# Where the mask matmuls of a causal attention stand in TensorE's order

**Profile.** The page is one execution under the profiler, slowest core; times in us unless marked ns, Lnnn a source line. Parts: engine busy times, 40 slices in busy tenths (PEclk is TensorE's granted clock), DMA queues, the critical chain, the costliest instruction groups (busy, mean ns, idle before and its releaser), DMA issues.

```text
span 1049.3 us, 30429 instructions
## 1 busy us (share of the span) xinstructions
PE 989.8 (94%) x12228; PEld 655.0 (62%) x12228; DVE 729.1 (69%) x1749; ACT 600.0 (57%) x835; POOL 332.7 (32%) x621
## 2 busy tenths in 40 slices
PE   3759799999999999999999999999999999999998
PEld 1436556757666665756766665766666575665565
DVE  3345778686877768686776868687777868666543
ACT  1324567566484747558474756748474765846444
POOL 6234362234224223323423232422422332131000
PEclk9976899999999999999999999999999999999999
DMA  5114041303121130402122040312113040202000
GB/s 164 31 51 111 19 110 29 111 19 99 38 73 50 46 93 19 110 29 74 50 65 73 24 115 19 94 44 70 53 41 97 20 111 13 63 12 62 12 12 11
DMA packets 68419, 61.33 MB, mean 58 GB/s; under 512 B 13109, under 2 KB 63925, under 8 KB 68149
## 3 DMA queue, kind: packets, MB, share of 16 engines
q1 hardware_dynamic: 68280, 59.39, 20.4%
HBM read 8.79 MB, written 4.19 MB: 12 GB/s over the span
## 4 chain that ended last, share of the span: by engine, by line
PE 85%; DVE 6%; ACT 5%; issue 3%; SPq 1%; DMA 0%; POOL 0%; DVEq 0%; ACTq 0%; POOLq 0%
PE psum L936 13%; PE psum L1031 11%; PE psum L1038 10%; PE psum L1050 10%; PE psum L923 6%; PE psum L907 6%; PE psum L887 5%; PE psum L874 4%; PE psum L973 3%; PE psum L991 3%; PE psum L979 3%; PE psum L1044 2%; PE psum L997 2%; PE psum L954 2%; ACT L589 2%
## 5 line engine op out<-in xcount | busy, mean ns | idle before, releaser
L695 DVE TENSOR_REDUCE nmaxS<-psum 128x8 f32<-128x1024 f32 x128 | 151.8, 1219 | 41.7 <-PE psum L887 41.4
L535 ACT ACTIVATE prob_x<-psum 77x1024 f32<-77x1024 f32 x128 | 125.3, 1017 | 54.1 <-PE psum L923 54.1
L1050 PE MATMUL psum<-xfT,lw 128*128 128x512 f32 x288 | 141.2, 609 | 1.7 <-ACT xfT L586 1.7
L535 ACT ACTIVATE prob_s<-psum 128x1024 f32<-128x1024 f32 x128 | 124.3, 1024 | 4.1 <-PE psum L887 3.9
L695 DVE TENSOR_REDUCE nmaxX<-psum 128x8 f32<-128x616 f32 x128 | 97.1, 794 | 34.0 <-PE psum L907 30.6
L1031 PE MATMUL psum<-lw,act_e 128*128 128x96 f32 x768 | 95.7, 278 | 0.0
L1031 PEld LDWEIGHTS psum<-lw,act_e 128*128 128x128 f32 x768 | 89.7, 192 | 6.1 <-issue 4.2
L856 DVE SCALAR_TENSOR_TENSOR fin<-psum,wts,fin 128x96 f32<-128x96 f32 x256 | 62.9, 309 | 35.4 <-PE psum L1031 33.2
L543 ACT ACTIVATE hx<-psum,b1e 128x512 f32<-128x512 f32 x32 | 22.0, 687 | 108.3 <-PE psum L973 108.3
L1050 PEld LDWEIGHTS psum<-xfT,lw 128*128 128x128 f32 x288 | 49.6, 189 | 45.8 <-issue 38.3
L887 PE MATMUL psum<-cw 64*64 64x256 bf16 x1024 | 77.8, 294 | 0.0
(11 more groups left out here) (164 smaller groups left out, 1973.9 us busy)
## 6 DMA issues: line engine op xcount, KB each, us to landing
stackTXq<-hiXq SPq DMA_DIRECT2D x48, 128.0 KB, 2.4
stackTSk<-hiSk SPq DMA_DIRECT2D x48, 128.0 KB, 2.5
stackTSq<-hiSq SPq DMA_DIRECT2D x48, 128.0 KB, 2.5
x_in<-x_rows SPq DMA_DIRECT2D x16, 256.0 KB, 3.1
stackTXq<-midXq SPq DMA_DIRECT2D x32, 128.0 KB, 2.4
stackTSk<-midSk SPq DMA_DIRECT2D x32, 128.0 KB, 2.8
stackTSq<-midSq SPq DMA_DIRECT2D x32, 128.0 KB, 2.4
result<-fin SPq DMA_DIRECT2D x16, 256.0 KB, 2.0
```

What stands on the lines that cost most here:

```text
L535: sc.activation(prob[stage][0:n, b % 2, u, :], src[0:n, :], ACT.Exp, scale=SCALE).then_inc(taken[stage, step], 1)
L695: dve.tensor_reduce(nmax[stage][:, b, :, 4 * u:4 * u + 4], src.rearrange("n (p c) -> n p c", p=2)[:, :, 0:4 * n] .rearrange("n p (i m) -> ...
L1050: ins = pe.matmul(dst[:, c * GT:(c + 1) * GT], w[:, c * P:(c + 1) * P], xfT[:], start=True, stop=True)
```

**Old kernel.**

| | before |
|---|---|
| median of 3 runs | 1053.54 us (1049.32 to 1053.57) |
| profiled execution, its own time | 1051.16 us |
| its span in the profile | 1049.3 us |
| TensorE matmul (PE) busy | 989.8 us, 94% of the span |
| VectorE (DVE) busy | 729.1 us, 69% |
| ScalarE (ACT) busy | 600.0 us, 57% |
| GpSimd (POOL) busy | 332.7 us, 32% |
| TensorE's share of the chain of work that ended last | 85% |
| score matmuls of S, line 907 and line 923 | 51.3 us and 50.7 us, 1,024 matmuls each |
| mask matmuls, line 887 | 77.8 us, 1,024 matmuls |

**Task.**

```python
q = _rms(heads(wq), qn_w)
k = _rms(heads(wk), kn_w)
v = heads(wv)
scores = jnp.einsum('bhqd,bhkd->bhqk', q, k) * HD ** (-0.5)
causal = jnp.tril(jnp.ones((T, T), bool))
scores = jnp.where(causal[None, None], scores, -jnp.inf)
attn = jax.nn.softmax(scores, axis=-1)
```

**Modification.** In both passes of S, unit 0 of a batch now returns after its eight score matmuls without adding its mask and without telling the readers that it is made. Unit 1 adds, after its own eight score matmuls, first the mask of unit 0's banks (and tells unit 0's readers), then its own mask. The two units of a batch stand side by side in TensorE's table in both passes of S. All five tables are new. ScalarE's, VectorE's, GpSimd's and SyncE's are cut here; the steps in them are the same, in another order.

```diff
@@ -71,28 +71,28 @@
 
 ORDER = {
     "PE": """
-        S.pv.2+4@3 M.e3.out+5@2 X.s2.1.0+2@5 X.s2.1.1+2@3 S.pv.3+4@1 X.pv.0+2@0 X.s2.2.0+2@5 X.s2.2.1+2@3 X.pv.1+2@7
-        X.s2.3.0+2@0 M.e0.up+5@5 X.pv.2+2@4 X.s2.3.1+2@0 X.xnT+1@7 S.wo+4@3 X.pv.3+2@4 X.xq+1@2 M.e2.l3+5@0
-        S.s1.0.0+3@5 S.s1.0.1+3@3 M.e0.out+5@7 M.e2.out+5@6 M.e1.out+5@2 X.w1.0+2@0 S.s1.1.0+3@6 X.w1.1+2@5
-        S.s1.1.1+3@3 S.s1.2.0+3@1 S.xfT+4@0 X.w2+2@5 M.e2.l1+4@6 X.xv+1@1 S.s1.2.1+3@2 X.s1.0.0+1@6 M.e1.w1+4@4
-        S.s1.3.0+3@6 S.s1.3.1+3@1 M.e3.down+4@0 S.gate+4@7 X.s1.0.1+1@4 S.v+3@1 X.s1.1.0+1@6 S.hT+2@0 S.nmT+3@3
-        X.s1.1.1+1@1 X.s1.2.0+1@6 X.s1.2.1+1@4 S.qk.0+2@0 S.qk.1+2@2 X.s1.3.0+1@0 X.s1.3.1+1@3 M.e2.l2+4@6 X.nmT+1@4
-        M.e3.up+4@1 M.e1.w2+4@4 S.s2.0.0+3@6 S.s2.0.1+3@0 S.s2.1.0+3@2 X.xk@6 S.s2.1.1+3@4 S.pv.0+3@7 S.s2.2.0+3@0
-        S.s2.2.1+3@2 S.pv.1+3@5 S.s2.3.0+3@0 X.s2.0.0+1@2 S.tk+2@4 S.tq+2@7 X.s2.0.1+1@0 S.s2.3.1+3@5""",
+        S.tk+3@4 S.tq+3@7 S.s2.3.0+4@0 S.s2.3.1+4@5 M.e3.out+5@3 S.pv.2+4@2 X.s2.1.0+2@0 X.s2.1.1+2@3 S.pv.3+4@6
+        X.pv.0+2@7 X.s2.2.0+2@0 X.s2.2.1+2@2 X.pv.1+2@5 X.s2.3.0+2@0 X.s2.3.1+2@6 X.xnT+1@4 M.e0.up+5@2 M.e2.l3+5@0
+        S.wo+4@2 X.pv.2+2@5 X.pv.3+2@0 X.xq+1@7 M.e0.out+5@4 M.e2.out+5@3 S.s1.0.0+3@5 S.s1.0.1+3@0 M.e1.out+5@2
+        X.w1.0+2@3 X.w1.1+2@4 S.s1.1.0+3@6 S.s1.1.1+3@2 S.xfT+4@5 X.w2+2@4 X.xv+1@5 S.s1.2.0+3@0 S.s1.2.1+3@2
+        M.e2.l1+4@6 M.e1.w1+4@4 X.s1.0.0+1@0 S.s1.3.0+3@6 S.s1.3.1+3@2 M.e3.down+4@0 S.v+3@1 X.s1.0.1+1@4 S.gate+4@7
+        S.hT+2@6 X.s1.1.0+1@4 X.s1.1.1+1@0 S.nmT+3@7 X.s1.2.0+1@2 S.qk.0+2@6 X.s1.2.1+1@4 X.s1.3.0+1@0 S.qk.1+2@7
+        X.s1.3.1+1@2 M.e2.l2+4@4 X.nmT+1@1 M.e3.up+4@2 S.s2.0.0+3@6 S.s2.0.1+3@0 M.e1.w2+4@4 S.s2.1.0+3@2 S.s2.1.1+3@6
+        X.xk@4 S.pv.0+3@5 S.s2.2.0+3@0 S.s2.2.1+3@2 S.pv.1+3@7 X.s2.0.0+1@0 X.s2.0.1+1@2""",
...
@@ -908,6 +911,9 @@
                                             q[r:r + BOUND, j, b * P:(b + 1) * P], k[r:r + BOUND, j, b * keys:(b + 1) * keys],
                                             start=stage == "X" or i == 0, stop=stage == "X", skip_group_check=True)
                     if stage == "S":
+                        if u == 0:
+                            return
+                        hide(bank_of(stage, ("s1", b, 0)), "later_key").then_inc(made[stage, ("s1", b, 0)], 1)
                         ins = hide(dst, "later_key")
                 elif kind == "nmT":
                     pe.wait_ge(sems[f"{pre}_nm"], now.at(f"{pre}_nm", 2))
@@ -924,6 +930,9 @@
                                             k[r:r + ROWS, j, b * keys:(b + 1) * keys], q[r:r + ROWS, j, b * P:(b + 1) * P],
                                             start=stage == "X" or i == 0, stop=stage == "X", skip_group_check=True)
                     if stage == "S":
+                        if u == 0:
+                            return
+                        hide(bank_of(stage, ("s2", b, 0)), "later_row").then_inc(made[stage, ("s2", b, 0)], 1)
                         ins = hide(dst, "later_row")
                 elif kind == "pv":
                     if stage == "X":
```

More of the change, by code:

```diff
@@ L82 @@
+        X.xk@4 S.pv.0+3@5 S.s2.2.0+3@0 S.s2.2.1+3@2 S.pv.1+3@7 X.s2.0.0+1@0 X.s2.0.1+1@2""",
     "ACT": """
[L83 to L86, removed]
+        M.e2.l2+5 M.e3.up+5 S.s2.0.0+4 S.s2.0.1+4 S.s2.1.0+4 S.s2.1.1+4 X.hi.k+1 S.s2.2.0+4 S.s2.2.1+4 S.ge+5
@@ L87 @@
+        X.s2.0.0+2 X.s2.0.1+2 S.hi.k+3 S.hi.q+3 S.s2.3.0+4 S.s2.3.1+4 X.s2.1.0+2 X.s2.1.1+2 X.s2.2.0+2 X.s2.2.1+2
+        X.s2.3.0+2 X.s2.3.1+2 X.xnT+1 M.e0.up+5 M.e2.l3+5 S.ss+4 X.hi.q+1 X.w1.0+2 X.w1.1+2 S.xfT+4 X.xv+1 M.e2.l1+4
+        M.e1.w1+4 M.e3.down+4 S.v+3 S.hT+2 S.nmT+3 S.qk.0+2 S.qk.1+2 S.sq+2 X.nmT+1""",
     "DVE": """
-        X.w2+2 S.ln+2 X.s1.0.0+1 S.s1.2.1+3 S.s1.3.0+3 S.s1.3.1+3 S.gate+4 S.nm+3 X.s1.0.1+1 X.s1.1.0+1 X.s1.1.1+1
-        X.s1.2.0+1 X.s1.2.1+1 S.g1+4 X.s1.3.0+1 X.s1.3.1+1 X.nm+1 S.qkn+2 M.e1.w2+4 X.ln X.r.k S.pv.0+3 S.pv.1+3
@@ L90 @@
-        S.g2+4 S.r.k+2 S.pv.2+3 S.r.q+2 S.pv.3+3 X.pv.0+1 S.at+3 X.pv.1+1 M.e3.out+4 X.pv.2+1 S.wo+3 X.pv.3+1 X.at+1
-        X.r.q S.s1.0.0+2 S.s1.0.1+2 M.e0.out+4 M.e2.out+4 M.e1.out+4 S.s1.1.0+2 S.s1.1.1+2 S.s1.2.0+2 S.fin+3""",
+        S.s1.3.0+5 S.s1.3.1+5 X.s1.0.1+3 S.nm+5 S.gate+6 X.s1.1.0+3 X.s1.1.1+3 X.s1.2.0+3 X.s1.2.1+3 X.s1.3.0+3
+        X.s1.3.1+3 X.nm+3 S.qkn+4 M.e1.w2+6 X.ln+2 S.pv.0+5 X.r.k+2 S.g1+6 S.pv.1+5 S.g2+6 S.r.k+4 M.e3.out+6 S.pv.2+5
+        S.r.q+4 S.pv.3+5 X.pv.0+3 S.at+5 X.pv.1+3 S.wo+5 X.pv.2+3 X.pv.3+3 X.at+3 X.r.q+2 M.e0.out+6 M.e2.out+6
@@ L92 @@
+        S.s1.0.0+4 M.e1.out+6 S.s1.0.1+4 S.s1.1.0+4 S.s1.1.1+4 S.fin+5 X.w2+3 S.ln+3 S.s1.2.0+4 S.s1.2.1+4 X.s1.0.0+2""",
     "POOL": """
-        S.lo.k+3 S.lo.q+3 X.lo.k+1 S.xf+4 X.lo.q+1 S.xl+3 X.xb+1 S.hn+2 X.xn""",
+        S.xl+3 S.hn+2 X.xb+1 X.xn S.lo.k+2 S.lo.q+2 S.xf+3 X.lo.k X.lo.q""",
     "SP": """
-        X.putm.q+1 M.store+5 S.nmD+3 X.load X.nmD+1 S.puth.k+2 S.puth.q+2 S.putm.k+2 S.putm.q+2 X.puth.k X.puth.q
+        M.store+5 X.putm.q+1 S.nmD+3 X.load X.nmD+1 S.puth.k+2 S.puth.q+2 S.putm.k+2 S.putm.q+2 X.puth.k X.puth.q
```

**After the run.** The kernel now needs 0.78% less time.

The kernel after the change takes 1044.04 us (median of 8 runs, 1040.92 to 1047.48), the kernel before beside it 1052.92 us: the ratio is 0.9922, with a 95% interval from 0.9905 to 0.9940. The change makes the kernel 0.8% faster, 8.9 us, where some 22 us were forecast (26 us saved, 4 us given back). The profiled execution has a span of 1041.7 us, 7.6 us less than that of before.

The account below looks back on a forecast made before the run. The prediction took TensorE to bound the kernel where the change acts. From 1052.92 us before, 26 us saved by joining and 4 us taken back for waits gave a forecast of 1031 us, within 1017 to 1046 us.

Parts of the forecast that it names:

- 26 us saved: TensorE in both passes of S: 0.20 us less for each batch and pass, 128 in all, by joining scores and masks.
- 4 us given back: Allowance against the saving, for waits from unit 0's later telling and the new order in the pipeline's filling: 4 us.
- What joining saves: TensorE, two units: sixteen scores 0.09 us less than twice 0.33; two masks in a row 0.35 instead of 0.46 us.
- TensorE bounds the kernel where the change acts: Between 500 and 550 us TensorE's matmuls are busy 49.83 of 50 us, so its savings shorten turns unless waits replace them.
- the later telling of unit 0: Unit 0's scores are told 0.35 to 0.5 us later; with VectorE a fifth free, this need not reach TensorE.
- The filling: Pipeline start, 60 to 110 us, TensorE busy only 35.96 us: a new order may move it several microseconds either way.
- The way to the other side: TensorE waits 0.35 us more for each of 128 pairs, 45 us, ending near 1072 us; slower by over 0.5%: chance 0.08.

**Why the prediction was right in direction and wrong in size.**

The forecast was 1031 us, some 22 us less than before: 26 us saved on TensorE, 4 us given back in waits. Measured were 8.9 us less. TensorE's busy time fell by 26.4 us, but its idle time grew by 18.8 us.

**The main cause of the gain is the joining of the masks, in an order that pays for it.** In the new order with each mask behind its own scores the kernel took 1058.2 us; with the masks joined, nothing else changed, it took 1044.0 us. A turn of the pipeline takes 58.97 us with joined masks and 59.96 us without, where it took 60.15 us before the change. The new order alone made the kernel slower than the 1052 us of before. It did so at its ends; from the first to the last of the 16 groups, counted at the transposition of S's row maxima, it took 873.0 us, against 874.0 us before. Joining four of the eight pairs in the old order made the kernel slower as well, 1058.1 us.

**What joining saves was right.** The prediction read from the cross-attention's rows that sixteen scores in a row cost less than twice eight, 0.57 us, and estimated 0.35 us for two masks in a row, from 256 columns at the pace of the scores; that gave 0.20 us a pair. Measured are 0.55 and 0.34 us, and so 1.12 - 0.89 = 0.23 us a pair, 29 us for the 128 pairs. The number of matmuls is the same; what went away is TensorE's change from one form of matmul to another. The Trainium skill, "TensorEngine Tiling (Array Packing)", section Key Properties, says that a change of tiling mode, unlike a change of tile, drains TensorE. The trace is in keeping with this, though no run shows the drain itself: alone, four masks hold the engine for 0.23 us, and four more behind them for 0.34 - 0.23 = 0.11 us.

**The step that failed is the 4 us taken back for waits**, with the sentences that TensorE bounds the kernel where the change acts (it does, but for one stretch of pass s2) and that the later telling of unit 0 need not reach TensorE because a fifth of VectorE's time is free. Of the 29 us, 7.6 us of the span are left: some 22 us were given back. Two things were mis-sized.

- Inside the turns 0.85 us of the 8 * 0.23 = 1.84 us is given back. The prediction looked at VectorE, whose wait for masks fell from 41.4 to 11.1 us. The wait came through ScalarE and the PSUM banks: TensorE reaches the next pair of banks sooner and finds ScalarE still at the exponential of the unit that stands in them. TensorE is idle for 0.32 and 0.50 us a turn there, 12.4 us in the whole trace, where the kernel before waited 0.6 us at these scores. ScalarE is busy for only 58% of the span, but from the first scores of pass s2 to the transposes behind the cross-attention's first batch it sets the pace: TensorE takes 9.16 us for this stretch with the masks joined and 9.18 us with those of pass s2 apart. So the three joined pairs in it bring nothing. With the masks of pass s2 apart a turn takes 59.21 us: of the net gain of 0.99 us a turn, 0.75 us come from pass s1 (the row maxima), whose reader is VectorE, and only 0.24 us from pass s2 (the exponentials), whose reader is ScalarE.
- At the two ends 1.8 and 6.6 us are lost. The prediction had named the filling as uncertain and not looked at the emptying. In the last turn the new table gives expert 0's first product a bank that holds expert 3's output until VectorE has done the gate chain; TensorE stands 5.29 us, and its next four matmuls run at the lower clock, 3.75 us in place of 1.91 us. With those products put ahead of the output in the last turn alone the kernel took 1037.8 us, and the end was as short as before, 60.0 us from the last group's maxima against 67.6 us. The 1.8 us of the filling were not tested; in the profiled runs of the other kernels it took between 111.9 and 120.4 us.

The sum of a turn by the measured terms, each counted from start to next start: 60.15 us become 59.96 us by the new order, less 1.84 us for eight joined pairs. Then 0.49 and 0.37 us are added at the two waits for ScalarE, 0.08 us at the products with v ahead of the second wait, and 0.18 us behind the last pair of s1 (0.52 us from its masks to the next step in place of 0.34 us, with no releaser named). A wait for VectorE that cost 0.27 us goes away. That makes 58.97 us, as measured. From the first group's maxima to the last's lie twelve full turns and three shorter ones, which together save 16.0 us, and the ends take 8.4 us back: 7.6 us of the span.

The range, 1017 to 1046 us, held the time only because it had been left wide on the side of less gain. The way to the other side that was named, a wait of 0.35 us more for every pair, gives 0.35 * 8 = 2.8 us a turn; 1.1 us came (0.49 + 0.37 + 0.08 + 0.18), so it was the right mechanism at two fifths of its size.

**What to carry to other kernels.**

Grouping matmuls of one form saves a change of form, here 0.23 us for two units with masks, but it tells the reader of the first unit later and brings TensorE to the next banks sooner: price the banks' reader (ScalarE or VectorE, start to end of its step) along with TensorE, pass by pass. A table of steps and banks that is good in the full turns can be bad in the last one, where the steps that used to lie between two users of a bank are no longer there; read the timeline of the last turn by itself. And taking away a wait of one engine in a full pipeline need not bring the wait's length: without the wait of 0.50 us, the turn became 0.17 us shorter.

**What the runs showed of the hardware.**

Behind a stretch in which TensorE did nothing for 5.29 us, its granted clock was 0.50 for 3.6 us (1.2 GHz), and then rose to full while it worked without a gap; four matmuls of 512 columns took 3.75 us in it and 1.91 us in the kernel before. So a wait of 5.3 us cost 7.6 us at the end of this kernel (67.6 us with it, 60.0 us without). That a second set of four masks costs 0.11 us behind the first, less than half of the first set's 0.23 us, had been estimated ahead of the change; the joined masks show it.
